# Each chain of a pipelined decoder ends and opens its step by itself

### What does this kernel compute?

```python
x = _layernorm(x + _L0_attn_ref(x, ...))             # A: local window of 32 and 64 pooled latents
x = _layernorm(x + _L0_xattn_ref(x, ctx_1024, ...))  # B: slot attention on the context, 3 iterations with a GRU
x = _layernorm(x + _L0_ffn_ref(x, ...))              # C: attention of 16 heads, experts for v and o
x = _layernorm(x + _L1_attn_ref(x, ...))             # D: state-space scan, 256 channels, 16 states
x = _layernorm(x + _L1_xattn_ref(ctx_1024, x, mask, ...))  # E: attention of 8 heads on context and x
x = _layernorm(x + _L1_ffn_ref(x, ...))              # F: one of 8 experts by argmax
```

### What does the change do?

The common counter and the common opening are replaced by one counter for each chain and one opening for each chain and engine. An engine opens a chain ahead of the chain's first instruction in the step and closes it (a drain that counts up) behind its last one. SyncE clears and opens the chains in the order a, c, e, each once its own counter is full; it has three clears of up to two ranges each and ten openings. The wait for the store of `X` comes ahead of e's opening only. The waits for an opening stand inside the loop's body at the first turn of each chain, so behind the jump back.

```diff
-        step_sems = [s_x, s_ctx, s_mask, s_ectx, s_out, s_step_done, *marks.round_sems]
-        cleared = range(step_sems[0].num, step_sems[-1].num + 1)
+        of_chain = {chain: [s for key, s in marks.sems.items() if key[0] in letters] for chain, letters in (("a", "AB"), ("c", "CD"), ("e", "EFH"))}
+        cleared = {"a": [[s_done["a"], s_x, s_ctx], of_chain["a"]], "c": [[s_done["c"]], of_chain["c"]],
+                   "e": [[s_done["e"], s_mask, s_ectx, s_out], of_chain["e"]]}
...
-        s_open = {engine: sem(f"step_open_{engine}") for engine in ENGINES}
+        CHAINS = {"a": ENGINES[:3], "c": ENGINES, "e": ENGINES[:3]}
+        s_open = {(chain, engine): sem(f"step_open_{chain}_{engine}") for chain, engines in CHAINS.items() for engine in engines}
...
-        def end_step(eng, engine):
-            eng.drain().then_inc(s_step_done, 1)
-            eng.wait_ge(s_open[engine], 1)
-            eng.sem_clear(s_open[engine])
+        def opened(eng, chain, engine):
+            eng.wait_ge(s_open[chain, engine], 1)
+            eng.sem_clear(s_open[chain, engine])
+
+        def closed(eng, chain):
+            eng.drain().then_inc(s_done[chain], 1)
...
         def cd_tensor(pe):
+            opened(pe, "c", "tensor")
             yield from c_tensor(pe)
             yield from d_tensor(pe)
+            closed(pe, "c")
...
         def cd_pool(g):
+            opened(g, "c", "pool")
             yield from c_pool(g)
             yield from d_pool(g)
...
             weave(TURNS[names]["pool"], **parts)
+            if "c" in parts:
+                closed(g, "c")
+                closed(g, "e")
...
-            if more:
-                sp.wait_ge(s_ctx, 64 if names == "a" else 32)
-                sp.wait_ge(s_x, 32 if names == "a" else 16)
+            if "a" in parts:
+                if more:
+                    sp.wait_ge(s_ctx, 64 if names == "a" else 32)
+                    sp.wait_ge(s_x, 32 if names == "a" else 16)
+                sp.wait_ge(s_done["a"], 3)
+                hand_over(sp, "a", more)
+            if "c" in parts:
+                sp.wait_ge(s_done["c"], 4)
+            if "a" in parts or "c" in parts:
+                hand_over(sp, "c", "a" in parts)
             if "e" in parts:
                 sp.wait_ge(s_out, 16)
-            if names != STEPS[-1]:
-                sp.wait_ge(s_step_done, 4)
-                sp.sem_clear(cleared)
-                for engine in ENGINES:
-                    sp.drain().then_inc(s_open[engine], 1)
+            if "c" in parts:
+                sp.wait_ge(s_done["e"], 4 if "e" in parts else 1)
+                hand_over(sp, "e", True)
+
+        def hand_over(sp, chain, goes_on):
+            for sems in cleared[chain]:
+                if sems:
+                    sp.sem_clear(range(sems[0].num, sems[-1].num + 1))
+            if goes_on:
+                for engine in CHAINS[chain]:
+                    sp.drain().then_inc(s_open[chain, engine], 1)
...
                 if names == "ace":
                     with v.Fori(0, FULL):
                         step_vector(v, names)
-                        end_step(v, "vector")
                 else:
                     step_vector(v, names)
-                    if names != STEPS[-1]:
-                        end_step(v, "vector")
```

More of the change, by code:

```diff
@@ L188, in sem @@
             return ctx.enter_context(nc.semaphore(name))
-        s_x = sem("x_loaded")
-        s_ctx = sem("context_loaded")
+        s_done = {"e": sem("step_done_e")}
         s_mask = sem("mask_loaded")
@@ L194, in build @@
         s_out = sem("x_stored")
-        s_step_done = sem("step_done")
+        s_done["c"] = sem("step_done_c")
+        s_done["a"] = sem("step_done_a")
+        s_x = sem("x_loaded")
+        s_ctx = sem("context_loaded")
         marks = Marks(sem, known)
-        step_sems = [s_x, s_ctx, s_mask, s_ectx, s_out, s_step_done, *marks.round_sems]
-        cleared = range(step_sems[0].num, step_sems[-1].num + 1)
-        assert [s.num for s in step_sems] == list(cleared)
         at, done = marks.at, marks.done
+        of_chain = {chain: [s for key, s in marks.sems.items() if key[0] in letters] for chain, letters in (("a", "AB"), ("c", "CD"), ("e", "EFH"))}
+        cleared = {"a": [[s_done["a"], s_x, s_ctx], of_chain["a"]], "c": [[s_done["c"]], of_chain["c"]],
+                   "e": [[s_done["e"], s_mask, s_ectx, s_out], of_chain["e"]]}
+        for ranges in cleared.values():
+            for sems in ranges:
+                assert [s.num for s in sems] == list(range(sems[0].num, sems[-1].num + 1)) if sems else True
         banks = ctx.enter_context(nc.psum_tensor("ps", [P, 8, BANK], F32))
@@ L2212, in f_scalar, with ab_scalar @@
             yield from norm_scalar(a, "F", 2)
-        def end_step(eng, engine):
-            eng.drain().then_inc(s_step_done, 1)
-            eng.wait_ge(s_open[engine], 1)
-            eng.sem_clear(s_open[engine])
+        def opened(eng, chain, engine):
[3 more added lines that the diff above has]
+            eng.drain().then_inc(s_done[chain], 1)
         def ab_tensor(pe, first):
+            if not first:
+                opened(pe, "a", "tensor")
             yield from a_tensor(pe, first)
             yield from b_tensor(pe)
+            closed(pe, "a")
         def ab_vector(v, ahead, first):
+            if not first:
+                opened(v, "a", "vector")
             yield from a_vector(v, ahead, first)
             yield from b_vector(v, ahead)
-        def ab_scalar(a):
+            closed(v, "a")
+        def ab_scalar(a, first):
+            if not first:
+                opened(a, "a", "scalar")
             yield from a_scalar(a)
             yield from b_scalar(a)
+            closed(a, "a")
         def cd_tensor(pe):
+            opened(pe, "c", "tensor")
             yield from c_tensor(pe)
             yield from d_tensor(pe)
+            closed(pe, "c")
         def cd_vector(v, ahead):
+            opened(v, "c", "vector")
             yield from c_vector(v)
             yield from d_vector(v, ahead)
+            closed(v, "c")
         def cd_scalar(a):
+            opened(a, "c", "scalar")
             yield from c_scalar(a)
             yield from d_scalar(a)
+            closed(a, "c")
         def cd_pool(g):
+            opened(g, "c", "pool")
             yield from c_pool(g)
@@ L2250, in ef_tensor @@
         def ef_tensor(pe):
+            opened(pe, "e", "tensor")
             yield from e_tensor(pe)
             yield from f_tensor(pe)
+            closed(pe, "e")
         def ef_vector(v):
+            opened(v, "e", "vector")
             yield from e_vector(v)
             yield from f_vector(v)
+            closed(v, "e")
         def ef_scalar(a):
+            opened(a, "e", "scalar")
             yield from e_scalar(a)
             yield from f_scalar(a)
+            closed(a, "e")
         STEPS = ("a", "ac", "ace", "last", "ce", "e")
@@ L2281, in step_scalar @@
             marks.begin()
-            weave(TURNS[names]["scalar"], **of(names, e=ef_scalar(a), c=cd_scalar(a), a=ab_scalar(a)))
+            weave(TURNS[names]["scalar"], **of(names, e=ef_scalar(a), c=cd_scalar(a), a=ab_scalar(a, names == "a")))
         def step_pool(g, names):
@@ L2363, in _ @@
                         step_pool(g, names)
-                        end_step(g, "pool")
                 else:
                     step_pool(g, names)
-                    if names != STEPS[-1]:
-                        end_step(g, "pool")
         @block.vector
@@ L2403, in _ @@
                         step_scalar(a, names)
-                        end_step(a, "scalar")
                 else:
                     step_scalar(a, names)
-                    if names != STEPS[-1]:
-                        end_step(a, "scalar")
         @block.tensor
@@ L2421, in _ @@
                         step_tensor(pe, names)
-                        end_step(pe, "tensor")
                 else:
                     step_tensor(pe, names)
-                    if names != STEPS[-1]:
-                        end_step(pe, "tensor")
         return marks
```

### What did one profiled run look like?

The page is one execution under the profiler, slowest core; times in us unless marked ns, Lnnn a source line. Parts: engine busy times, 40 slices in busy tenths (PEclk is TensorE's granted clock), DMA queues, the critical chain, the costliest instruction groups (busy, mean ns, idle before and its releaser), DMA issues.

```text
span 5869.7 us, 85071 instructions
## 1 busy us (share of the span) xinstructions
PE 5087.4 (87%) x30880; PEld 3883.0 (66%) x30880; DVE 4246.5 (72%) x9788; ACT 2870.7 (49%) x6658; POOL 1642.0 (28%) x513
## 2 busy tenths in 40 slices
PE   5576998979899897989989798998979899898877
PEld 3454776757677675867767586776758677675645
DVE  3367787877778787777878777787877778776743
ACT  1234554545555454555545455554545555454433
POOL 2042423223142322314232231423223142322310
PEclk6778999999999999999999999999999999999989
DMA  1000000000000000000000000000000000000000
GB/s 41 13 1 9 1 7 10 1 16 1 16 1 7 10 1 16 1 16 1 7 10 1 16 1 16 1 7 10 1 16 1 16 1 7 10 1 9 1 9 2
DMA packets 76766, 45.05 MB, mean 8 GB/s; under 512 B 7306, under 2 KB 75892, under 8 KB 76276
## 3 DMA queue, kind: packets, MB, share of 16 engines
q1 hardware_dynamic: 76276, 38.76, 2.5%
HBM read 36.65 MB, written 2.10 MB: 7 GB/s over the span
## 4 chain that ended last, share of the span: by engine, by line
PE 65%; DVE 18%; issue 6%; DMA 5%; POOL 3%; ACT 3%; SPq 1%; DVEq 0%; ACTq 0%; POOLq 0%
PE ps L1914 12%; PE ps L1904 12%; PE ps L1894 6%; DMA area<-in_ctx 4%; PE ps L1258 4%; DVE area L1677 4%; PE ps L835 3%; PE ps L826 3%; PE ps L1615 3%; PE ps L416 3%; POOL area L1470 2%; PE ps L497 2%; PE ps L1239 2%; DVE area L1311 2%; PE ps L1250 2%
## 5 line engine op out<-in xcount | busy, mean ns | idle before, releaser
L1963 DVE CUSTOM_DVE_ANT_0 area<-ps,area 128x512 f32<-128x512 f32 (+1 forms) x1024 | 697.2, 681 | 539.5 <-PE ps L1914 535.1
L1914 PE MATMUL ps<-kvT,area 128*128 128x512 f32 (+1 forms) x2048 | 1005.5, 573 | 75.9 <-DVE area L1963 74.0
L1904 PE MATMUL ps<-area 128*128 128x128 f32 (+1 forms) x7680 | 1026.2, 278 | 19.2 <-DVE area L1983 19.0
L1904 PEld LDWEIGHTS ps<-area 128*128 128x128 f32 (+1 forms) x7680 | 947.9, 193 | 39.1 <-DVE area L1983 27.4
L1470 POOL TENSOR_TENSOR area<-area 128x2048 f32<-128x2048 f32 x128 | 576.0, 4500 | 1355.3 <-DVE area L1375 794.1
L2059 ACT ACTIVATE area<-ps 128x512 f32<-128x512 f32 (+1 forms) x1024 | 583.4, 570 | 728.1 <-PE ps L1894 723.2
L1759 POOL TENSOR_TENSOR area<-area 128x1024 f32<-128x1024 f32 x128 | 303.9, 2396 | 1411.9 <-ACT area L1715 716.4
L1894 PEld LDWEIGHTS ps<-ident,area 128*128 128x128 f32 (+1 forms) x3840 | 464.0, 143 | 345.8 <-issue 162.9
L1894 PE MATMUL ps<-ident,area 128*128 128x128 f32 (+1 forms) x3840 | 605.5, 278 | 44.6 <-ACT area L2059 21.7
L1486 POOL TENSOR_TENSOR area<-area 128x2048 f32<-128x2048 f32 x96 | 469.1, 4892 | 523.9 <-DVE area L1399 385.4
L1081 ACT ACTIVATE area<-ps,area 128x256 f32<-128x256 f32 (+1 forms) x624 | 288.9, 469 | 572.3 <-DVE area L1032 572.3
(11 more groups left out here) (378 smaller groups left out, 9232.4 us busy)
## 6 DMA issues: line engine op xcount, KB each, us to landing
area<-in_ctx SPq DMA_DIRECT2D x32, 768.0 KB
e_mask<-in_mask_BxS_bf SPq DMA_DIRECT2D x16, 200.1 KB, 3.3
X<-in_x SPq DMA_DIRECT2D x16, 128.0 KB, 2.1
out<-X SPq DMA_DIRECT2D x16, 128.0 KB, 1.8
area<-in_ctx SPq DMA_DIRECT2D x32, 32.5 KB
kvT<-in_L_ffn_Wq SPq DMA_DIRECT2D x1, 512.0 KB
area<-in_L_ffn_Wk SPq DMA_DIRECT2D x1, 512.0 KB
f_we<-in_L_ffn_We SPq DMA_DIRECT2D x1, 512.0 KB
```

Source lines behind the costliest of these rows:

```text
L1904: m = pe.matmul(pf[:, 2, 0:P], SE.pT[g % E_RING][0:erows(t), t % 4, :], SE.kv[0:erows(t), t, :], start=t == 0, stop=t == ET - 1)
L1914: pe.matmul(pf[:, 0, 0:hi - lo], SE.q[:, h, P * i:P * i + P], kvT[0][:, lo:hi], start=True, stop=True)\
L1963: mark(v, "vector", v.tensor_tensor_reduce(out=z.s[n % 2][:, lo:hi], in0=pf[:, 0, 0:hi - lo], in1=z.neg[:, lo:hi], scale=1.0, scalar=z.mx[ ...
```

### How long did it take before?

| | before |
|---|---|
| time, median of 3 | 5870.94 us (5870.15 to 5876.82) |
| profiled execution, own time / span | 5871.48 / 5869.7 us |
| mean granted clock of TensorE | 0.938 |
| busy: PE / PEld | 5087.4 us (87%) / 3883.0 us (66%) |
| busy: DVE / ACT / POOL | 4246.5 us (72%) / 2870.7 us (49%) / 1642.0 us (28%) |
| chain that ended last, by engine | PE 65%, DVE 18%, issue 6%, DMA 5% |

### Faster or slower?

The kernel needs nearly the same time, 0.24% less.

| | before | after |
|---|---|---|
| time, median of 7 | 5870.69 us (5866.06 to 5876.82) | 5857.84 us (5849.9 to 5863.12) |
| ratio to before | | 0.9976, 95% interval 0.9965 to 0.9987 |
| profiled execution, own time / span | 5871.48 / 5869.7 us | 5860.38 / 5858.6 us |
| mean granted clock of TensorE | 0.938 | 0.942 |
| PE / DVE / ACT busy | 5087.4 / 4246.5 / 2870.7 us | 5104.1 / 4248.2 / 2869.6 us |

The change took 12.9 us off, 0.22%. The work is the same; what changed is who waits where at the end of a step. The kernel's lines moved down by 8 in the blocks' code (L1360 is now L1368, L1851 is L1859), and by 38 for the transfers that SyncE issues (L2312 is L2350).

The account below looks back on a forecast made before the run. It took the step's common end as the bound: VectorE finishes last, and engines wait for their opening before jumping back. Gains of 30 and 4 us less 6 us cost gave 28 us net: 5843 us, range 5822 to 5864 us.

Parts of the forecast that it names:

- TensorE will have jumped and starts when chain e opens: Step's common end: TensorE, idle for 9 us, jumps long before and starts near 1254.1 instead of 1258.12.
- VectorE still has to jump itself, 3.1 us, and starts 1.1 us earlier: VectorE's first copy after the jump back: at 1255.7 instead of 1256.77, as VectorE finishes last and must still jump.
- 1.4 us more, since the gate's product waited for late transposes: VectorE's copy L1366 waited 2.79 us for TensorE's L1216; with the first transposes early, 1.4 us of that goes.
- 12 x 2.5 = 30 us: At the 12 jumps back of 13 rounds: 2.5 us gained at each, 30 us in all.
- Two more closings and openings cost 0.4 us a step, 6 us: Per engine in each of 15 steps: added closings and openings cost 0.4 us, 6 us in all.
- The feared way to the other side: Mid-step drains stop TensorE and VectorE without slack: 3 us a step, 45 us against 34 gained, 5882 us; slower 0.07.
- Four ends outside the loop, 4 us: Four step ends outside the jumps: earlier opening of c may give 1 us each, 4 us in all.

### Why was the prediction right, and which of its terms were not?

The measured 5857.8 us lie in the range of 5822 to 5864, and faster was forecast. But they lie 14.8 us above the 5843 us of the forecast: its sum of 28 us was more than twice the 12.9 us measured, and only the width of the range covers that. The main cause of the gain is the one named: an engine's wait for SyncE's opening of the next step now stands behind the jump back to the head of the loop, so TensorE has jumped when its opening comes. With that wait moved in the kernel before and nothing else, for TensorE alone, the kernel took 5856.0 us against 5871.7 us; with the separate chains kept and the waits put back ahead of the jump, it took 5873.7 us against 5871.6 us. The separate chains with their closings as placed brought nothing beside this: with the one common opening kept and only the waits of all four engines moved behind the jump, it took 5853.9 us.

- **"TensorE will have jumped and starts when chain e opens": right.** Times here are medians of the 12 steps behind a jump back, counted from the moment at which the store of the finished sequence is issued. TensorE's first transposes came at 3.0 us, where they had come at 6.1 us. Its branch back now began 2.2 us before that issue, and the jump was over before the opening came.
- **"VectorE still has to jump itself, 3.1 us, and starts 1.1 us earlier": jump right, gain too large for want of the drain.** The jump took 3.1 us, but VectorE's first copy of the new step came only 0.45 us earlier (5.00 us for 5.45). The missing part went to the new drain that closes chain e on VectorE: it stands in front of the last instructions of the step, which then do not overlap the instructions before them, and it lengthened that stretch by 0.68 us. With all closings moved to the end of the step the first copy came at 4.39 us, the forecast 1.1 us earlier.
- **"1.4 us more, since the gate's product waited for late transposes": the term that was mis-sized.** The gate is the product with `c_wgT`, early in the new step, whose result VectorE waits for and copies. Its copy came 1.0 us earlier in all, so behind the first copy only 0.5 to 0.6 us were gained. With TensorE early, the gate's first weight load follows VectorE's first copy by 2.9 us in each of five kernels; it was 3.6 us in the kernel before and 3.8 us with the waits put back ahead of the jump, where TensorE jumps late. What ends there then is no longer TensorE's start but VectorE's statistics, ScalarE's normalisation and its copy, for which TensorE's last transposes wait. The chain of waits of the kernel after has them in a row:

```profile
1265.31 0.18 DVE lnt L297
...
1265.51 0.21 ACT lnt L310
...
1265.99 0.79 ACT kvT L1881
...
1266.82 0.37 PE ps L1859
1267.18 1.81 PE ps L1224 x4
```

  A further 0.1 to 0.2 us went back in the matmuls themselves: the gate's four spanned 2.02 us in all 12 steps after, 1.54 to 2.02 us before (median 1.95). TensorE had been idle ahead of them and the granted clock was at 0.50, that is 1.2 GHz. After, it stayed there through the gate; before, the gate began later, and in part of the steps the clock rose within it, as in this stretch of the kernel before, from 2.7 us behind VectorE's first copy on (busy time, then the granted clock, DMA share and GB/s):

```profile
1259.50:1262.50 3.00, 3.00 (x14) 2.81 (x13) 0.42 (x1) 2.46 (x4) 0.00 (x0) 0.55 0.00 0
```

  In the kernel after, by thirds of the 9 us from VectorE's first copy on (busy time, then the granted clock, DMA share and GB/s):

```profile
1263.80:1266.80 3.00, 2.40 (x10) 2.00 (x10) 1.80 (x10) 1.22 (x4) 0.00 (x0) 0.50 0.23 59
1266.80:1269.80 3.00, 2.98 (x7) 2.11 (x8) 0.70 (x2) 1.60 (x3) 0.00 (x0) 0.50 0.00 0
1269.80:1272.80 3.00, 3.00 (x18) 2.05 (x17) 3.00 (x7) 2.70 (x4) 0.00 (x0) 0.93 0.02 5
```

- **"12 x 2.5 = 30 us" for the 12 jumps back: measured 11.6 us**, 0.96 us a step in the mean, which is also what the gate's copy came earlier in the mean. With all closings at the end of the step it was 22.1 us. That the gate's copy alone sets the step is not shown: with only TensorE's wait moved, and no separate chains, it came 0.6 us earlier and the mean step was 1.0 us shorter.
- **"Two more closings and openings cost 0.4 us a step, 6 us": about half of what was measured, but not in the way that was thought.** With the nine closings of TensorE, VectorE and ScalarE moved to the end of the step the kernel took 5845.8 us, 12.1 us less, and 5849.3 us with VectorE's closing of chain e alone moved. The estimate took a drain on SyncE, 0.06 us, as the measure; on VectorE the drain for chain e ended with the instruction in flight, and the next one started 0.59 us later. How those 0.68 us a step become time is not shown. In the traces a typical step did not get shorter with the closings moved (median 341.4 us, and 341.2 with the one, for 341.3), though its first copy came 0.5 to 0.6 us earlier. The mean fell by four steps of 12, and by two with the one closing, in which TensorE's granted clock was back at 1.00 about 2 to 4 us sooner. Whether the moved drains bring that about is open. The feared way to the other side, 45 us for drains in the midst of a step, was too large: moving all nine gave back 12.1 us, and eight of them together no more than lies within the spread of the runs.
- **"Four ends outside the loop, 4 us": not settled.** The last three steps and the end took 844.3 us for 851.0 in the profiled executions. But with only TensorE's wait moved and no separate chains, the sum of the same three steps fell as far, to 842.1 us from 848.7 us, so this cannot be put down to the early opening of chain c.

### What carries over to other kernels?

In a hardware loop with a long body, put the wait for permission at the head of the body and not at its end, so that an engine that finishes early pays for its jump while others still work. Here that alone, with the common opening kept, took 17.7 us off; the whole change took 12.9. A drain that signals can be dear in front of an engine's last dependent instructions: signal a finished part where the engine stops anyway, if nobody waits for it sooner, which took another 12.1 us off here. Look at single steps and not only at their mean before you say why: the same mean can come from a few steps. An engine that finishes last, like VectorE here, pays for its own jump in any order, so look at which engine that is before counting the gain.

### What did the runs show of the hardware?

- A jump back costs far more than its branch. From the branch to the next instruction it took 2.9 to 3.6 us on VectorE in the kernel before, where the branch itself is 0.07 us, and 3.4 to 4.2 us on TensorE, where the record of the branch is itself that long. The Trainium skill's page "Advanced Engine Details and Errata", section "Control Flow Timing", gives about 108 ns for a compare and branch. VectorE's record of the branch, 0.07 us, is of that order; until work goes on it takes over forty times that.
- Behind each of TensorE's 12 branches back the trace has one packet of 16 KB on an instruction queue, 0.9 to 1.6 us after the branch and 0.9 to 1.6 us long.
- VectorE's jump took 3.9 us in the median (3.7 to 4.3) where all engines waited at the head for a common opening, and 3.1 us or less in the median in all other kernels. The packet of 8 KB that starts about 1.0 us after VectorE's branch took 0.8 to 1.2 us in nine of the 12 jumps of that kernel, and 0.3 to 0.6 us in all other kernels. No run tells what slowed it.
- One drain between two instructions of VectorE that otherwise overlap their neighbours opened a gap of 0.59 us and lengthened the stretch by 0.68 us in each of the 12 steps.
- Steps with the same work differ by 3 to 4 us within one execution, and part of that goes with the moment at which the granted clock rises. With all closings at the end, three steps took 338.0 to 338.5 us where it rose 8.2 to 8.4 us after the store's issue, and eight took 340.6 to 341.7 us where it rose after 10.6 to 11.3 us; but one took 340.3 us though it rose after 7.1 us, so that moment is not all.
